# Wide cross attention: value folding dealt out singly over the iterations, with an own PSUM bank and ScalarE copies

### What is the reference?

```python
q = split_heads(xq, W_q)                 # (16, 16 heads, 128, 64)
k = split_heads(xk, W_k)                 # xk = xv = ctx_1024, (16, 77, 128)
v = split_heads(xv, W_v)
scores = jnp.einsum('bhqd,bhkd->bhqk', q, k) / jnp.sqrt(jnp.float32(HD))
scores = jnp.where(mask[None, None, :, :], jnp.float32(NEG), scores)
attn = jax.nn.softmax(scores, axis=-1)
ctx = jnp.einsum('bhqk,bhkd->bhqd', attn, v)
ctx = ctx.transpose(0, 2, 1, 3).reshape(xq.shape[0], xq.shape[1], H * HD)
return jnp.einsum('bsf,fd->bsd', ctx, W_o)
```

### What does the change do?

Keys and values get one PSUM bank each (`pK`, `pV`) in place of the shared pair, and a pair of semaphores each. A fold now waits for the copy of the fold before it, where it waited for the one before that. ScalarE copies the values, VectorE still the keys. The first chunk of values is folded ahead of the iterations, alternating with the first four keys. The other 36 quarters are dealt out, two to four an iteration, over the iterations 0 to 13, and stand singly between scores, transposes and mixing; before, they came four or eight in a row near an iteration's end. The four keys of an iteration are dealt out singly too, and VectorE's row statistics move to the end of its iteration.

```diff
-CHUNK_AT = {0: (0, 1), 2: (2,), 3: (3,), 4: (4,), 5: (5,), 7: (6,), 8: (7,), 10: (8,), 11: (9,)}
+VALUE_AT = ((1,) * 4, (2,) * 3, (2, 3), (3,) * 3, (4,) * 2, (4,) * 2, (5,) * 2, (5, 5, 6), (6,) * 3, (7,) * 2, (7,) * 2, (8,) * 2,
+            (8, 8, 9), (9,) * 3)
...
-    s = Sems(nc, ctx, "wide", "xn xt xtc made kept sc mx ex sum rec nrm pt ptc y res stats zero")
+    s = Sems(nc, ctx, "wide", "xn xt xtc key_made key_kept value_made value_kept sc mx ex sum rec nrm pt ptc y res stats zero")
...
-        pM = [pb(f"pM{i}", [128, 512]) for i in range(2)]
+        pK, pV = pb("pK", [128, 512]), pb("pV", [128, 512])
...
-        def fold_keys(pe, n, group, h):
-            wait(pe, s.kept, n - 1)
-            pe.matmul(pM[n % 2][:, 0:GB * C2], m.score_w[:, h, :], m.ck[:, 0, GB * group:GB * group + GB, :],
-                      start=True, stop=True).then_inc(s.made, 1)
-        def fold_values(pe, n, i, k):
+        def fold_keys(pe, n):
+            wait(pe, s.key_kept, n)
+            pe.matmul(pK[:, 0:GB * C2], m.score_w[:, n % H, :], m.ck[:, 0, GB * (n // H):GB * (n // H) + GB, :],
+                      start=True, stop=True).then_inc(s.key_made, 1)
+        def fold_values(pe, n):
+            i, k = divmod(n, 4)
             rows = min(128, B * C2 - 128 * i)
-            wait(pe, s.kept, n - 1)
-            pe.matmul(pM[n % 2][0:rows, :], ctxT[:, 128 * i:128 * i + rows], m.value_w[:, 4 * k:4 * k + 4, :],
-                      start=True, stop=True).then_inc(s.made, 1)
-        def keep_keys(dve, n, group, h):
-            wait(dve, s.made, n + 1)
+            wait(pe, s.value_kept, n)
+            pe.matmul(pV[0:rows, :], ctxT[:, 128 * i:128 * i + rows], m.value_w[:, 4 * k:4 * k + 4, :],
+                      start=True, stop=True).then_inc(s.value_made, 1)
+        def keep_keys(dve, n):
+            group, h = divmod(n, H)
+            wait(dve, s.key_made, n + 1)
             wait(dve, s.sc, 3 * GB * (group - 1))
-            dve.tensor_copy(keys[:, group % 2, :, h, :],
-                            pM[n % 2][:, 0:GB * C2].rearrange("p (b k) -> p b k", b=GB)).then_inc(s.kept, 1)
-        def keep_values(dve, n, i, k):
+            dve.tensor_copy(keys[:, group % 2, :, h, :], pK[:, 0:GB * C2].rearrange("p (b k) -> p b k", b=GB)).then_inc(s.key_kept, 1)
+        def keep_values(act, n):
+            i, k = divmod(n, 4)
             rows = min(128, B * C2 - 128 * i)
-            wait(dve, s.made, n + 1)
+            wait(act, s.value_made, n + 1)
             if i >= 2:
-                dve.wait_ge(stored[i % 2], 16 * stores_until(i - 2))
-            dve.tensor_copy(made[0:rows, i % 2, 4 * k:4 * k + 4, :],
-                            pM[n % 2][0:rows, :].rearrange("p (h f) -> p h f", h=4)).then_inc(s.kept, 1)
+                act.wait_ge(stored[i % 2], 16 * stores_until(i - 2))
+            act.activation(made[0:rows, i % 2, 4 * k:4 * k + 4, :], pV[0:rows, :].rearrange("p (h f) -> p h f", h=4),
+                           ACT.Copy).then_inc(s.value_kept, 1)
...
-                t = next(t for t, chunks in CHUNK_AT.items() if i in chunks)
-                group = 4 if t // GB + 1 < B // GB else 0
-                sp.wait_ge(s.kept, made_before(t) + group + 4 * CHUNK_AT[t].index(i) + 4)
+                sp.wait_ge(s.value_kept, 4 * i + 4)
...
-            for h in range(H):
-                fold_keys(pe, h, 0, h)
+            for n in range(4):
+                fold_values(pe, n)
+                fold_keys(pe, n)
+            for n in range(4, H):
+                fold_keys(pe, n)
             for t in range(N):
-                n, b = made_before(t), t - 1
-                group, chunks = t // GB + 1, CHUNK_AT.get(t, ())
-                more = 4 if group < B // GB else 0
+                b = t - 1
+                nk, nv = H + 4 * t, values_before(t)
+                more_k = 4 if nk < H * B // GB else 0
+                more_v = len(VALUE_AT[t]) if t < len(VALUE_AT) else 0
                 if t < B:
                     wait(pe, s.xtc, t + 1)
-                    wait(pe, s.kept, made_before(GB * (t // GB)) if t >= GB else H)
-                    for g in range(3):
-                        scores(t, g)
+                    wait(pe, s.key_kept, H * (t // GB + 1))
+                    scores(t, 0)
+                    if more_v > 0:
+                        fold_values(pe, nv)
+                    scores(t, 1)
+                    if more_k:
+                        fold_keys(pe, nk)
+                    scores(t, 2)
                 if t + 1 < B:
                     wait(pe, s.xn, t + 2)
                     wait(pe, s.res, t - 1)
                     pe.transpose(XT, xn[:, (t + 1) % 2, :], m.ident[:, :]).then_inc(s.xt, 1)
                 if 0 <= b < B:
                     turn(b, 0)
-                for h in range(more // 2):
-                    fold_keys(pe, n + h, group, GB * (t % GB) + h)
+                if more_v > 1:
+                    fold_values(pe, nv + 1)
+                if more_k:
+                    fold_keys(pe, nk + 1)
                 if 0 <= b < B:
                     pe.wait_ge(loaded[b % DEEP], 32 * (b // DEEP + 1))
                     wait(pe, s.res, b)
                     wait(pe, s.xtc, min(t + 2, B))
                     mix(b, 0)
                     turn(b, 1)
-                for h in range(more // 2, more):
-                    fold_keys(pe, n + h, group, GB * (t % GB) + h)
+                if more_v > 2:
+                    fold_values(pe, nv + 2)
+                if more_k:
+                    fold_keys(pe, nk + 2)
                 if 0 <= b < B:
                     mix(b, 1)
                     turn(b, 2)
-                for j, i in enumerate(chunks):
-                    for k in range(4):
-                        fold_values(pe, n + more + 4 * j + k, i, k)
+                if more_v > 3:
+                    fold_values(pe, nv + 3)
+                if more_k:
+                    fold_keys(pe, nk + 3)
                 if 0 <= b < B:
                     mix(b, 2)
...
-            for h in range(H):
-                keep_keys(dve, h, 0, h)
+            for n in range(H):
+                keep_keys(dve, n)
             normalise(dve, m, xn[:, 1, :], 1).then_inc(s.xn, 1)
             for t in range(N):
-                n = made_before(t)
-                group, chunks = t // GB + 1, CHUNK_AT.get(t, ())
-                more = 4 if group < B // GB else 0
+                nk = H + 4 * t
+                more_k = 4 if nk < H * B // GB else 0
                 if t >= 2:
                     wait(dve, s.y, t - 1)
                     dve.tensor_tensor(m.x[:, t - 2, :], m.x[:, t - 2, :], Y, ALU.add).then_inc(s.res, 1)
                 if t < B:
-                    for g in range(3):
-                        top(t, g)
+                    top(t, 0)
+                    top(t, 1)
+                if more_k:
+                    keep_keys(dve, nk)
+                if t < B:
+                    top(t, 2)
+                if t + 2 < B:
+                    wait(dve, s.xt, t + 1)
+                    normalise(dve, m, xn[:, t % 2, :], t + 2).then_inc(s.xn, 1)
+                if t < B:
+                    total(t, 0)
+                if more_k:
+                    keep_keys(dve, nk + 1)
+                if t < B:
+                    total(t, 1)
+                if more_k:
+                    keep_keys(dve, nk + 2)
+                if t < B:
+                    total(t, 2)
+                if more_k:
+                    keep_keys(dve, nk + 3)
                 if t >= 2:
                     wait(dve, s.res, t - 1)
                     row_stats(dve, m, s.stats, t - 2)
-                if t + 2 < B:
-                    wait(dve, s.xt, t + 1)
-                    normalise(dve, m, xn[:, t % 2, :], t + 2).then_inc(s.xn, 1)
-                for h in range(more // 2):
-                    keep_keys(dve, n + h, group, GB * (t % GB) + h)
-                if t < B:
-                    total(t, 0)
-                for h in range(more // 2, more):
-                    keep_keys(dve, n + h, group, GB * (t % GB) + h)
-                if t < B:
-                    total(t, 1)
-                for j, i in enumerate(chunks):
-                    for k in range(4):
-                        keep_values(dve, n + more + 4 * j + k, i, k)
-                if t < B:
-                    total(t, 2)
...
+            for n in range(4):
+                keep_values(act, n)
             for t in range(N):
-                b = t - 1
+                b, nv = t - 1, values_before(t)
+                more_v = len(VALUE_AT[t]) if t < len(VALUE_AT) else 0
                 if t < B:
                     expo(t, 0)
+                if more_v > 0:
+                    keep_values(act, nv)
                 if t + 1 < B:
                     wait(act, s.xt, t + 2)
                     wait(act, s.sc, 3 * t)
                     keep(b, 0)
                 if t < B:
                     expo(t, 1)
```

(20 more changed lines are left out.)

### Where does the old version spend its time?

The page is one execution under the profiler, slowest core; times in us unless marked ns, Lnnn a source line. Parts: engine busy times, 40 slices in busy tenths (PEclk is TensorE's granted clock), DMA queues, the critical chain, the costliest instruction groups (busy, mean ns, idle before and its releaser), DMA issues. The chain is left out here.

```text
span 809.3 us, 15107 instructions
## 1 busy us (share of the span) xinstructions
PE 694.0 (86%) x4446; PEld 484.2 (60%) x4462; DVE 526.3 (65%) x1429; ACT 437.2 (54%) x1416; POOL 196.8 (24%) x262
## 2 busy tenths in 40 slices
PE   3899999978959999997646799999767879999998
PEld 1566666656436666655434477777544545677788
DVE  6888888882737777775598677878857661212132
ACT  1677777754124355546344388888635665333413
POOL 3444445500002222223121535344112220000000
PEclk9999999979979999999959599999879999999999
DMA  7100000000043453535000000000020000101001
GB/s 229 33 1 1 0 0 0 2 1 1 0 135 89 143 151 85 156 106 139 1 0 1 1 2 2 0 0 0 2 79 0 1 1 14 52 27 50 15 1 53
DMA packets 55703, 31.81 MB, mean 39 GB/s; under 512 B 1773, under 2 KB 53990, under 8 KB 55654
## 3 DMA queue, kind: packets, MB, share of 16 engines
q1 hardware_dynamic: 54933, 30.69, 13.4%
q10 hardware_dynamic: 720, 0.52, 0.2%
HBM read 20.07 MB, written 11.14 MB: 39 GB/s over the span
## 5 line engine op out<-in xcount | busy, mean ns | idle before, releaser
L871 ACT ACTIVATE wide_prob<-wide_pS,wide_mx 128x77 f32<-128x77 f32 x256 | 61.2, 355 | 86.3 <-DVE wide_mx L805 86.3
L573 POOL TENSOR_TENSOR self_kmask<-self_qk,headmask_s 128x512 f32<-128x512 f32 x64 | 66.1, 1063 | 77.9 <-DVE self_qk L517 77.9
L619 ACT ACTIVATE self_prob<-self_pS,self_mx 128x128 f32<-128x128 f32 x256 | 73.1, 370 | 21.8 <-DVE self_mx L521 21.5
L1297 DVE TENSOR_TENSOR eo<-ex_pE,b 64x512 f32 (+1 forms) x32 | 22.0, 688 | 90.3 <-PE ex_pE L1264 90.1
L861 POOL TENSOR_TENSOR wide_prob<-wide_prob,wide_rec 128x385 f32<-128x385 f32 (+1 forms) x48 | 41.9, 875 | 152.4 <-DVE wide_rec L812 152.4
L421 PE MATMUL self_pS<-self_kmask,self_qk 128*128 128x512 f32 x128 | 69.7, 628 | 2.6 <-POOL self_kmask L573 2.1
L1279 ACT ACTIVATE ex_hT<-ex_pH,ex_b 128x512 f32<-128x512 f32 x64 | 41.6, 688 | 54.8 <-DVE ex_b L1290 41.4
L619 ACT ACTIVATE cross_prob<-cross_pS,cross_mx 128x77 f32<-128x77 f32 x256 | 62.6, 337 | 10.3 <-DVE cross_mx L521 9.3
L758 PE MATMUL wide_pX<-wide_mixed,wide_probT 128*128 128x128 f32 (+1 forms) x320 | 46.7, 286 | 20.4 <-ACT wide_probT L879 12.0
L758 PEld LDWEIGHTS wide_pX<-wide_mixed,wide_probT 128*128 128x128 f32 (+1 forms) x320 | 42.6, 196 | 32.5 <-ACT wide_probT L879 11.5
L1264 PEld LDWEIGHTS ex_pE<-w,ex_hT 128*128 128x128 f32 x512 | 58.3, 192 | 3.3 <-issue 3.3
(11 more groups left out here) (239 smaller groups left out, 1603.1 us busy)
## 6 DMA issues: line engine op xcount, KB each, us to landing
wide_mixed<-wide_mixed_hbm SPq DMA_DIRECT2D x16, 576.0 KB, 4.4
wide_mixed_hbm<-wide_made SPq DMA_DIRECT2D x7, 616.0 KB
w<-in_L_ffn_w_dram SPq DMA_DIRECT2D x16, 256.0 KB, 2.9
x<-in_x_dram SPq DMA_DIRECT2D x4, 256.0 KB, 4.2
out_dram<-cb_res SPq DMA_DIRECT2D x4, 256.0 KB, 2.3
wide_mixed<-wide_mixed_hbm SPq DMA_DIRECT2D x16, 40.0 KB, 4.4
ctx_raw<-in_ctx_dram SPq DMA_DIRECT2D x1, 616.0 KB
wide_mixed_hbm<-wide_made SPq DMA_DIRECT2D x1, 608.0 KB
```

Of the source, the lines that this page charges most:

```text
L573: pool.tensor_tensor(kmask[:, p, own, :], k.unsqueeze(1).broadcast_to([128, HG, K]), m.headmask[:, own].unsqueeze(2).broadcast_to([128, HG ...
L619: ins = act.activation(prob[:, g % 2, i, 0:K], SC(g)[:, i, :], ACT.Exp, bias=mx[:, g % 2, i:i + 1])
L871: ins = act.activation(prob[:, t % 2, C2 * h:C2 * h + C2], SC(g)[:, j, :], ACT.Exp, bias=mx[:, t % 2, h:h + 1])
```

### How long did it take before?

| | us |
|---|---|
| median of three runs | 811.43 |
| the profiled execution's own time | 811.15 |
| its span in the trace | 809.3 |
| PE busy (TensorE matmuls) | 694.0 |
| DVE busy (VectorE) | 526.3 |
| ACT busy (ScalarE) | 437.2 |
| POOL busy (GpSimd) | 196.8 |
| copies of keys out of pM, 64 | 30.5 |

### Faster or slower?

Change in run time: +2.8%.

The kernel got slower: 832.69 us (median of four runs, 831.80 to 837.74) against 811.21 us on the same chip (four runs), a ratio of 1.028 with a 95% interval of 1.023 to 1.032. The profiled execution took 831.80 us, its span is 829.9 us; before, 811.15 and 809.3.

What follows compares the result with a forecast made beforehand. TensorE was taken to bound the wide stage. About 1 us gained through iteration 1, 5.5 gained in iterations 2 to 11 and 2.5 lost in 12 and 13 made about 4 gained: likeliest 807 us, range 800 to 815.

Steps and rivals of the forecast that it cites:

- the hole in iteration 1: TensorE's 8.40 us wait of the first mixing matmul for values from HBM; its going was to gain 9 us in iteration 1.
- one key bank would make the lead-in a serial chain: 16 key folds ahead of iteration 0: a key every 1.36 us instead of 0.68, about 25.5 us instead of 12.8, 12.7 lost.
- iteration 0 would gain 4.7 us by losing four of its quarters: Iteration 0, 13.2 us with eight value quarters, was to take about 8.5 with four, spread.
- iterations 2 to 11 would gain 5.5 us: 23 single quarters instead of 32: 9 to 10 us gained, about 4 given back by one key bank and less filler.
- every chunk but the first and the last would come back in time: Value chunks' return from HBM: the prediction counted no wait for the chunks between first and last.
- the round trip of the first chunk: From the first four quarters' end to the mixing: 16 us before; the chunk now leaves 25 us or more ahead of use.
- Quarters in iterations 12 and 13: Six value quarters placed in iterations 12 and 13 fill waits in part and cost 2.5 us.
- The two signs by which it would end slower: Key-bank stalls in every folding iteration and a late last chunk: about 817 us; slower had a chance of 0.24.
- a single key bank that stalls every iteration: In the folding iterations, the single key bank would stall each by 1 us; part of the slower case, about 817 us.
- the last chunk coming late: The last value chunk, finished only at iteration 13's end, would come late; part of the slower case, about 817 us.

### Why was the prediction wrong?

It forecast 807 us, 800 to 815, and the kernel took 832.69. The slowdown has two causes, and each was shown by taking it out. The larger is that two slow stores of values no longer had the time that they need: with their pieces cut into other row counts the changed kernel took 815.52 us, 17.2 less. The other is the single PSUM bank of the keys in the lead-in, the 16 key folds ahead of iteration 0: with a second bank there it took 818.61 us, 14.1 less. With both remedies it took 801.90 us, 1.1% below the kernel before the change. The forecast had most of the lead-in's loss in its sum and nothing for the stores; of the 26 us between 807 and 832.69 the stores are 17, the lead-in and iteration 0 nearly 7.

In what follows a chunk is 128 context rows of mixed values, folded in four quarters, and is stored in pieces, one for each sequence that it holds rows of.

- **That the hole in iteration 1 would go: right.** The change sends the first chunk of values out ahead of the iterations. The hole of 8.40 us in front of the first mixing matmul vanished and the iteration fell from 20.68 to 11.14 us; 9 us gained had been forecast, 9.5 were. With both costs taken out the kernel is 9.3 us faster than before, and nearly all of that is this hole: the other stretches of the stage then come out even within 1 us.
- **That one key bank would make the lead-in a serial chain: right in the mechanism, too small in size.** One bank gave a key every 1.36 us instead of every 0.68, just as reckoned. The forecast had a loss of 12.7 us and it was 16.0, because the chain kept TensorE waiting after each key until its granted clock fell from 1.00 to 0.51 at 217 us; the last six keys then took 1.96 us each, 3.6 us more. With two banks in turn the clock held 1.00 there. The trace of before had a sign of what a fallen clock costs: after the hole in iteration 1 the same six mixing matmuls took 1.65 us instead of 0.83.
- **That iteration 0 would gain 4.7 us by losing four of its quarters: wrong in size, for the most part by the same cause.** It gained 1.2, since it began at half clock (its first scores took 1.88 us instead of 1.01). With two key banks in the lead-in, and so the full clock, it took 9.5 us instead of 12.0, a gain of 3.7.
- **That iterations 2 to 11 would gain 5.5 us: the steady part was about right, one wait was missing.** With the slow stores out of the way these ten took 107.5 us instead of 112.4, 4.9 gained. As changed they took 114.4: 6.9 us were lost in iteration 9 alone. The steady gain isn't owed to the single placing. Before, an iteration with four quarters took 11.8 us and one without 9.06, or 0.68 a quarter; the nine quarters that left this stretch for others are worth about 6.1 us by that, an estimate, which is more than the whole gain.
- **That every chunk but the first and the last would come back in time: the step that failed.** The forecast checked the round trip of the first chunk, 16 us, feared a delay for the last, and put the wait for all the others at nothing without a reason. The chunks 5 and 8 needed 23.2 and 18.7 us from store to load. Before, chunk 5 had been folded in iteration 5 for use in iteration 9, and chunk 8 in iteration 10 for use in 14; the change folds their last quarters in the middle of iterations 7 and 12. ScalarE waited 4.4 us to overwrite chunk 5's buffer, TensorE 5.5 us for the load behind chunk 8, and after that wait TensorE ran at half clock for some 12 us, which put 1.9 us on iteration 15 too. The row that would have told was in the trace before the change: a store of chunk 5 begun at 294.06 whose load followed at 319.23, with nobody waiting.
- **What made the stores slow, and why that cost time only now,** is settled by two runs. Cutting the piece of 53 rows into 48 and 5, and that of 74 into 64 and 10, brought both stores to about 7 us with nothing else moved, and the kernel to 815.52 us: it was the row counts and not other traffic. Folding the values earlier and leaving the stores slow brought the same time, 815.72 us: a slow store costs nothing while it has slack. The slow piece moved at 22 GB/s with 53 rows and at 43 with 74. The Trainium skill, page "DMA: Bandwidth & Descriptors", section "Why a DMA increments its semaphore by 16 and not by 1", says that a copy is spread over the largest number of engines, up to 16, that divides the size of its slowest dimension on both sides: 1 for 53 rows, 2 for 74. The trace agrees, as the rate doubles with that number, and so does the cut into 48 and 64 rows. It agrees for 76 rows (4 engines by that rule) with 82 to 94 GB/s, and for 23 rows (1 engine) with 20 to 25.
- **Quarters in iterations 12 and 13: about right.** Forecast was a cost of 2.5 us, it was 3.3; there were no key folds beside them to hide the last mixing's wait, and 1.1 us of it stayed in each.
- **The two signs by which it would end slower, about 817 us: neither came.** One was a single key bank that stalls every iteration. All waits of key folds for their bank add up to 6.9 us, and they are the twelve of 0.57 us in the lead-in; in the iterations TensorE never stood idle in front of a key fold. The other was the last chunk coming late. Its load followed its store by 6.3 us, and the mixing of its sequences waited for no transfer. Slower was given a chance of 0.24, but the slowdown came by another way.

What stays open: the lead-in with two key banks still takes 17 to 18 us instead of 12.9. The four value quarters may account for it (a pair of a value and a key fold every 1.81 us, where a key alone took 0.68), but no run took them out. Since nearly all that the change can gain is the hole, the obvious smaller change, to fold only the first chunk ahead of the iterations and leave the shared pair of banks and VectorE's copies as they were, is a rival design, and no run tried it. Whether ScalarE's taking over the copies is itself worth anything was not tried either.

### What carries over to other kernels?

When work is moved closer to its user, look up the slowest of the transfers that it feeds, not the first or the median: idle slack hides a slow one, and the trace shows it as the time from store to dependent load. Cut transfers so that their outer row count has a large divisor up to 16, where the kernel allows it: here a piece of 53 rows ran at 22 GB/s, and cut into 48 and 5 its chunk took 6.8 us instead of 23.2 from store to load. Before one bank replaces two, count what the lead-in does, where no other work fills the wait between a fold and its copy, and add what the falling clock costs the work behind it, here 3.6 us in the lead-in and 2.5 in iteration 0.

### What did the runs show of the hardware that was not expected?

- Two stores of about the same size and layout differ threefold with the rows of their pieces: 1 MB as 53 + 75 rows took 23.2 us to the load behind it, as 48 + 5 + 75 rows 6.8; 54 + 74 rows took 18.7, and 54 + 64 + 10 took 7.2.
- TensorE's granted clock fell from 1.00 to 0.51 in a stretch of short waits, 0.57 us after each key's 0.79 us of matmuls, with no long gap before it, and it came back only in iteration 0. With two banks in turn, and those waits gone, it kept 1.00 over the same folds.
- In iteration 9 a wait of ScalarE for a buffer, 4.4 us, went with a loss of 6.9 us: TensorE then ran two groups of matmuls at the slower pace (a value quarter in 1.92 us instead of 1.02), and the load behind the same store added 1.4.
